# Attention stage: products on the whole array, eight idle products per batch, the last sum one iteration later

### Which function is being tuned?

```python
h = state_space_layers(x)                     # (64, 750, 64) -> (64, 187, 64)
h = h + attention(layernorm(h), ...)          # 4 heads of 16, the change is here
h = h + experts(layernorm(h), ...)            # 16 experts, 2 per token

def attention(inputs, ...):
    x = (inputs - mu) * rsqrt(var + 1e-05) * ln_gamma + ln_beta
    q, k, v = (split_heads(x @ W.T + b) for W, b in ...)
    pos = (rel @ Wpos.T + bpos).reshape(t, t, h, hd)
    qk_score = einsum('bhtd,bhsd->bhts', q + u_bias, k)
    pos_score = einsum('bhtd,tshd->bhts', q + v_bias, pos)
    attn = softmax((qk_score + pos_score) / sqrt(hd), axis=-1)
    ctx = einsum('bhts,bhsd->bhtd', attn, v)
    return ctx @ Wo.T + bo
```

### What was edited?

Operands of the products are widened: `w_q`, `w_k`, `w_v`, `xT`, `xn`, `v` and `probsT` get 128 partitions, with zeros in the new rows; `xT`, `q_v`, `q_u` and `contextT` get 32 more zero columns, so that a window of 128 columns can begin at each tile; `scores` gets a tail for the same reason. The new rows of the outputs are not read. Eight bf16 products of 128x128 by 512 columns of ones (`idle`) are put into each iteration, 14 more ahead of the stage; they write `ps_s`, which is free between the `add` step and the next iteration. The `sum` step becomes a chain of its own, so that it is done in the iteration after, at 5.5, with a semaphore of its own (`added`); the product `context` of the next batch waits for it. GpSimd and VectorE clear the new rows once, ahead of the stage.

```diff
@@ -892,18 +892,22 @@
             ("variance", 1, at + 1.2), ("root", 1, at + 1.4), ("scale", 1, at + 2.4)]
 
 
+START_IDLE = 14
+IDLE = (5.6, 5.7, 8.3, 8.4, 11.1, 11.2, 12.9, 14.0)
 ATTENTION = [
     [("load", 32, 0)],
     normalise(5.6) + normalise(8.3) + [("turn", 1, 13.0), ("affine", 1, 13.9)],
     [("q", 1, 2.9), ("q_out", 1, 4.6), ("rel", 1, 5.4), ("rel_out", 1, 7.3), ("kv", 1, 8.1), ("kv_out", 1, 10.0),
      ("fill", 1, 10.5)],
     [("store_rel", 32, 0), ("load_pos", 64, 3.0)],
-    [(("qk", 0), 1, 0), (("qk", 1), 1, 1.0), ("add", 1, 2.05), ("top", 1, 3.7), ("shift", 1, 5.4)]
+    [(("qk", 0), 1, 0), (("qk", 1), 1, 1.0), ("add", 1, 2.05)] + [(("idle", n), 0, at) for n, at in enumerate(IDLE)]
+    + [("top", 1, 3.7), ("shift", 1, 5.4)]
     + [(("exp", h), 1, at) for h, at in enumerate((5.7, 8.0, 9.0, 11.0))],
     [("inverse", 1, 0), ("divide", 1, 0.2),
      (("probs", 0, 0), 1, 2.0), (("probs_out", 0, 0), 1, 3.0), (("probs", 0, 1), 1, 4.5), (("probs_out", 0, 1), 1, 5.5),
      (("probs", 1, 0), 1, 7.2), (("probs_out", 1, 0), 1, 7.95), (("probs", 1, 1), 1, 9.9), (("probs_out", 1, 1), 1, 10.8),
-     ("context", 1, 11.5), ("context_out", 1, 13.0), ("w_o", 1, 13.95), ("sum", 1, 14.8)],
+     ("context", 1, 11.5), ("context_out", 1, 13.0), ("w_o", 1, 13.95)],
...
-    xn = sb("xn", [HALF, 2, E])
-    xT = sb("xT_att", [E + 2, RING, 2 * HALF])
-    q_v = sb("q_v", [HEADS * ROWS, 2 * HALF])
-    q_u = sb("q_u", [HEADS * ROWS, RING, 2 * HALF])
+    xn = sb("xn", [128, 2, E])
+    xT = sb("xT_att", [128, RING, HALF + 128])
+    q_v = sb("q_v", [HEADS * ROWS, HALF + 128])
+    q_u = sb("q_u", [HEADS * ROWS, RING, HALF + 128])
     kT = sb("kT", [HEADS * ROWS, RING, TOKENS])
...
-    v = sb("v", [HALF, RING, 2, HEADS * ROWS])
+    v = sb("v", [128, RING, 2, HEADS * ROWS])
...
-    scores = sb("scores", [HALF, RING, HEADS, 2, TOKENS])
+    scores_wide = sb("scores", [HALF, RING, HEADS * 2 * TOKENS + 128 - REST])
+    scores = scores_wide[:, :, 0:HEADS * 2 * TOKENS].rearrange("p r (h c s) -> p r h c s", h=HEADS, c=2)
...
-    probsT = sb("probsT", [HALF, 2, HEADS, 2, HALF])
-    contextT = sb("contextT", [HEADS * ROWS, 2 * HALF])
+    probsT = sb("probsT", [128, 2, HEADS, 2, HALF])
+    contextT = sb("contextT", [HEADS * ROWS, HALF + 128])
+    filling = sb("filling", [128, 512], BF16)
...
-            elif k == 5 and name == "sum":
-                dve.wait_ge(output_done, before)
+            elif k == 6 and name == "sum":
+                dve.wait_ge(output_done, count_through(chains, 5, b))
 
                 if due(32 * turn):
                     dve.wait_ge(stored[place], 32 * turn)
                 dve.tensor_tensor(result[:, place, :, :].rearrange("p c e -> p (c e)"), ps_c[0:HALF, 256:256 + 2 * E],
                                   residual[:, place, :, :].rearrange("p c e -> p (c e)"), ALU.add)\
-                   .then_inc(output_done, 1)
+                   .then_inc(added, 1)
...
     @block.gpsimd
     def _(pool):
+        pool.memset(xT[:, :, :], 0.0)
+        pool.memset(filling[:, :], 1.0)
+        pool.memset(q_v[:, 2 * HALF:], 0.0)
+        pool.memset(q_u[:, :, 2 * HALF:], 0.0)
+        pool.memset(contextT[:, 2 * HALF:], 0.0).then_inc(padded, 1)
...
     @block.tensor
     def _(pe):
         pe.wait_ge(weights_in, 16 * 9)
+        pe.wait_ge(padded, 1)
+
+        def fill_wait():
+            pe.matmul(ps_s[:, 0, :], filling[:, 0:128], filling[:, :], start=True, stop=True)
+
+        for _ in range(START_IDLE):
+            fill_wait()
         pe.wait_ge(ones, 1)
...
+        def whole(c):
+            return slice(c * HALF, c * HALF + 128)
...
                     a = c * HEADS * REL
-                    last = pe.matmul(ps_q[0:HALF, a:a + HEADS * REL], q_v[:, tile(c)],
+                    last = pe.matmul(ps_q[:, a:a + HEADS * REL], q_v[:, whole(c)],
                                      p_pos[:, :, :].rearrange("p h r -> p (h r)"), start=True, stop=True)
                 last.then_inc(project_done, 1)
...
-                    last = pe.matmul(ps_s[0:HALF, h, c * TOKENS:(c + 1) * TOKENS], q_u[head(h), place, tile(c)],
+                    last = pe.matmul(ps_s[:, h, c * TOKENS:(c + 1) * TOKENS], q_u[head(h), place, whole(c)],
                                      kT[head(h), place, :], start=True, stop=True)
                 last.then_inc(score_done, 1)
+            elif name[0] == "idle":
+                if name[1] == 0:
+                    pe.wait_ge(score_done, before)
+                fill_wait()
             elif name[0] == "probs":
                 _, c, half = name
                 pe.wait_ge(output_done, before)
-                a, keys = half * HALF, HALF if half == 0 else REST
                 for h in range(HEADS):
-                    last = pe.transpose(ps_t[0:keys, tile(h)], scores[:, place, h, c, a:a + keys],
+                    a = (2 * h + c) * TOKENS + half * HALF
+                    last = pe.transpose(ps_t[:, tile(h)], scores_wide[:, place, a:a + 128],
                                         ident[0:HALF, 0:HALF])
                 last.then_inc(output_done, 1)
...
             elif name == "context":
 
 
                 pe.wait_ge(output_done, before)
-                for half, keys in ((0, HALF), (1, REST)):
+                if due(count := count_through(chains, 6, b - 1)):
+                    pe.wait_ge(added, count)
+                for half in range(2):
                     for h in range(HEADS):
-                        last = pe.matmul(ps_c[head(h), 0:2 * HALF], v[0:keys, place, half, h * ROWS:(h + 1) * ROWS],
-                                         probsT[0:keys, half, h, :, :].rearrange("p c t -> p (c t)"),
+                        last = pe.matmul(ps_c[head(h), 0:2 * HALF], v[:, place, half, h * ROWS:(h + 1) * ROWS],
+                                         probsT[:, half, h, :, :].rearrange("p c t -> p (c t)"),
                                          start=half == 0, stop=half == 1)
                 last.then_inc(output_done, 1)
             elif name == "w_o":
                 pe.wait_ge(output_done, before)
                 for c in range(2):
-                    last = pe.matmul(ps_c[0:HALF, 256 + c * E:256 + (c + 1) * E], contextT[:, tile(c)], w_o[:, :],
+                    last = pe.matmul(ps_c[:, 256 + c * E:256 + (c + 1) * E], contextT[:, whole(c)], w_o[:, :],
...
```

More of the change, by code:

```diff
@@ L905 @@
      (("probs", 1, 0), 1, 7.2), (("probs_out", 1, 0), 1, 7.95), (("probs", 1, 1), 1, 9.9), (("probs_out", 1, 1), 1, 10.8),
-     ("context", 1, 11.5), ("context_out", 1, 13.0), ("w_o", 1, 13.95), ("sum", 1, 14.8)],
+     ("context", 1, 11.5), ("context_out", 1, 13.0), ("w_o", 1, 13.95)],
+    [("sum", 1, 5.5)],
     [("store", 32, 0)]]
@@ L1013, in attention @@
     ident = sb("ident_att", [128, 128])
-    w_q = sb("w_q", [E + 2, 2, HEADS * ROWS])
-    w_k = sb("w_k", [E + 1, HEADS * ROWS])
-    w_v = sb("w_v", [E + 1, HEADS * ROWS])
+    w_q = sb("w_q", [128, 2, HEADS * ROWS])
+    w_k = sb("w_k", [128, HEADS * ROWS])
+    w_v = sb("w_v", [128, HEADS * ROWS])
     w_o = sb("w_o", [HEADS * ROWS, E])
@@ L1052, in attention @@
     ones = sem("att_ones")
+    padded = sem("att_padded")
     constant = sem("att_constant")
@@ L1055, in attention @@
     encoding_out = sem("encoding_out")
-    normal_done, project_done, skew_done, score_done, output_done = \
-        [sem(name) for name in ("normal_done", "project_done", "skew_done", "score_done", "output_done")]
+    normal_done, project_done, skew_done, score_done, output_done, added = \
+        [sem(name) for name in ("normal_done", "project_done", "skew_done", "score_done", "output_done", "added")]
     loaded = [sem(f"loaded_att{p}") for p in range(RING)]
@@ L1097, in do @@
                 scored = fixed(sp, count_through(chains, 4, b - RING))
-                output = fixed(sp, count_through(chains, 5, b - RING))
+                output = fixed(sp, count_through(chains, 6, b - RING))
                 sp.wait_ge(skew_done, written)
@@ L1103, in do @@
                     sp.wait_ge(score_done, scored)
-                    sp.wait_ge(output_done, output)
+                    sp.wait_ge(added, output)
                 for c in range(2):
@@ L1113, in do @@
                 first, second = halves(attended[b])
-                sp.wait_ge(output_done, count_through(chains, 5, b))
+                sp.wait_ge(added, count_through(chains, 6, b))
                 sp.dma_start(first, result[:, place, 0, :]).then_inc(stored[place], 16)
@@ L1125, in _ @@
         act.wait_ge(weights_in, 16 * 9)
+        act.wait_ge(padded, 1)
         act.wait_ge(encoded, 1)
@@ L1138, in do @@
                     act.wait_ge(project_done, count)
-                act.activation(xT[0:E, place, :], ps_x[0:E, 0:2 * HALF], ACT.Identity,
+                act.activation(xT[0:E, place, 0:2 * HALF], ps_x[0:E, 0:2 * HALF], ACT.Identity,
                                scale=affine[:, 0:1], bias=affine[:, 1:2]).then_inc(normal_done, 1)
@@ L1145, in do @@
```

(33 more changed lines are left out.)

### Where does the old version spend its time?

One profiled execution on the slowest core, in us unless ns is written; L12 is line 12 of the kernel. 1 busy time (PEld: TensorE's weight loads), 2 busy tenths in 40 slices (PEclk: granted clock), 3 DMA queues, 4 the chain that ended last, 5 costly groups with the idle time before them and its releaser, 6 DMA issues. The chain is left out here.

```text
span 8972.2 us, 129302 instructions
## 1 busy us (share of the span) xinstructions
PE 6765.0 (75%) x43074; PEld 2730.9 (30%) x43074; DVE 7239.1 (81%) x7063; ACT 5487.0 (61%) x11302; POOL 6180.4 (69%) x4103
## 2 busy tenths in 40 slices
PE   5777777777777777777777777777777588878888
PEld 1222222222222222222222222222222266653333
DVE  5788988888888888888888888888887577755555
ACT  4566666666666666666666666666665455543333
POOL 4788888888888888888888888888886533320000
PEclk8677777777777777777777777777777555558898
DMA  5777878878877878877777887787776444430000
GB/s 160 241 266 259 267 262 270 263 267 264 264 264 262 266 267 271 260 265 259 263 262 259 272 267 261 261 266 263 263 262 223 148 115 113 113 101 6 8 7 7
DMA packets 979162, 1937.61 MB, mean 216 GB/s; under 512 B 583752, under 2 KB 666701, under 8 KB 978589
## 3 DMA queue, kind: packets, MB, share of 16 engines
q1 hardware_dynamic: 978589, 1930.46, 66.0%
HBM read 1459.34 MB, written 438.45 MB: 212 GB/s over the span
## 5 line engine op out<-in xcount | busy, mean ns | idle before, releaser
L690 DVE TENSOR_TENSOR_SCAN h<-ps_d,b_x 128x750 f32<-128x750 f32 (+1 forms) x3584 | 5905.9, 1702 | 866.6 <-ACT ps_d L597 392.4
L597 ACT ACTIVATE ps_d<-ps_d,decay 128x750 f32<-128x750 f32 (+2 forms) x6144 | 3483.9, 622 | 2056.5 <-PE ps_d L821 2036.5
L727 POOL TENSOR_TENSOR b_x<-b_x,b_in 128x750 f32<-128x750 f32 x2048 | 3292.4, 1647 | 665.8 <-DMA b_x<-u_rows 491.2
L821 PE MATMUL ps_d<-stack,pick 96*128 96x238 bf16 (+6 forms) x9728 | 2175.0, 337 | 1235.7 <-DVE h L690 1161.0
L730 POOL TENSOR_TENSOR b_x<-b_x,b_in 128x750 f32<-128x750 f32 (+1 forms) x1536 | 2475.0, 1643 | 623.3 <-DMA b_x<-u_rows 621.5
L850 PE MATMUL ps_y<-h,c_out 128*32 128x256 f32 x21504 | 2052.2, 471 | 550.1 <-DVE h L690 327.7
L821 PEld LDWEIGHTS ps_d<-stack,pick 96*128 96x128 bf16 x9728 | 744.5, 106 | 2947.8 <-DVE h L690 1945.1
L615 ACT ACTIVATE y_sb<-ps_y 128x512 f32<-128x512 f32 (+1 forms) x1408 | 828.2, 588 | 226.4 <-PE ps_y L850 216.2
L850 PEld LDWEIGHTS ps_y<-h,c_out 128*32 128x32 f32 x21504 | 503.7, 121 | 1432.5 <-ACT y_sb L615 527.0
L1644 POOL TENSOR_TENSOR root_ffn<-root_ffn,power_ffn 125x3 f32<-125x3 f32 x32 | 27.2, 851 | 707.5 <-DVE root_ffn L993 707.5
L1607 DVE TENSOR_TENSOR weighted<-ps_m,active 128x375 f32<-128x375 f32 x512 | 257.5, 545 | 303.3 <-ACT active L1489 301.2
(11 more groups left out here) (158 smaller groups left out, 5646.7 us busy)
## 6 DMA issues: line engine op xcount, KB each, us to landing
b_x<-u_rows SPq DMA_DIRECT2D x1536, 750.0 KB, 5.6
y_scratch<-y_sb SPq DMA_DIRECT2D x384, 768.0 KB, 7.0
b_x<-u_rows SPq DMA_DIRECT2D x256, 748.0 KB, 5.8
spread<-rel_sc SPq DMA_DIRECT2D x128, 423.0 KB
y_scratch<-y_sb SPq DMA_DIRECT2D x128, 384.0 KB, 4.7
pos<-spread SPq DMA_DIRECT2D x128, 280.5 KB
stack<-part SPq DMA_DIRECT2D x96, 187.5 KB, 5.5
y_nat<-y_scratch SPq DMA_DIRECT2D x1024, 12.0 KB, 4.0
```

The costliest lines, as they stand in the source:

```text
L597: last = act.activation(d, d, ACT.Exp, scale=decay[:, stage, e:e + 1])
L690: dve.tensor_tensor_scan(h[:, g % 2, place * wide:(place + 1) * wide], ps_d[:, d_slot(stage, s), 0:wide], b_x[:, slot, half:half + wide], ...
L727: last = pool.tensor_tensor(b_u, b_u, b_in[0][:, 0:n], ALU.mult)
L821: last = pe.matmul(to[:, a:b], pick[:, r, :], stack[stage][:, q, a - j * n:b - j * n], start=True, stop=True)
```

### What were the times without the change?

| | |
|---|---|
| median of 3 runs | 8974.37 us (8934.39 to 8977.53) |
| the profiled execution: its own time | 8974.32 us |
| its span | 8972.2 us |
| mean granted TensorE clock | 0.754 |
| TensorE busy | 6765.0 us (75%) |
| VectorE busy | 7239.1 us (81%) |
| ScalarE busy | 5487.0 us (61%) |
| GpSimd busy | 6180.4 us (69%) |

### Did it help?

Change in run time: -0.64%.

The changed kernel takes 8910.98 us (median of 11 runs, 8891.69 to 8937.47), the kernel before 8972.41 us (median of 11, 8934.39 to 8987.96). The ratio is 0.9936, 95% interval 0.9923 to 0.9948: about 57 us faster by the ratio, 61 by the medians, where 132 were forecast. The profiled execution has a span of 8908.9 us and a mean granted clock of 0.792 (before 0.754).

What follows compares the result with a forecast made beforehand. TensorE at 1.2 GHz was taken to pace the attention stage, afterwards the VectorE and ScalarE loop at 11.9 us a batch: 2.3 x 64 = 147 us gained, less about 12 us for setup and slow stretches, giving 8,840 us, range 8,785 to 8,990.

Steps and rivals of the forecast that it cites:

- The clock rises: Attention stage: full products and eight idle ones hold 2.4 GHz in most stretches; idle products add at most 2.7 us a batch.
- TensorE no longer sets the pace: Attention stage: at 2.4 GHz TensorE needs 9 to 11 us a batch, so the loop through VectorE and ScalarE paces.
- Moving the sum removes the wait: VectorE, attention stage: the 2.86 us wait for the last product goes; the inverse could start when the exponentials end.
- Each operation keeps its length: Attention loop through VectorE and ScalarE: timed from the old kernel's rows, the next inverse 11.5 us after the sum before ended.
- 11.9 us a batch: Attention stage: length of a batch paced by the loop through VectorE and ScalarE, 11.5 us plus hand-overs.
- The base: Attention stage before the change: 14.19 us on each of 64 batches, from which 2.3 us a batch were to be gained.
- The other side: Attention stage: clock stays at 0.5, idle products add up to 5.3 us, about 17 us a batch, 9,155 us; slower: chance 0.14.

### Why was the prediction wrong?

The measured outcome, 0.64% faster, has two causes of nearly the same size. Step by step from the kernel before, the mean of a batch was 13.87 us; 13.47 with the moved sum alone; 13.15 with the idle products as well; 13.04 with the widened products too, which is the changed kernel. So 0.40 us came from taking the sum out of the loop, and 0.43 from the idle (0.32) and the widened products (0.11), with which the granted clock went from 0.56 to 0.92. Each is the mean of one trace. Over 63 steps that is 52 us. The forecast was a gain of 2.3 us a batch, from 14.19 to 11.9. Of the 1.46 us that are missing, 0.70 are a wait and a slowed multiply that stayed in the loop, 0.44 a floor that was put too low, and 0.32 a start that was put too high.

**The clock rises.** Forecast: full products and idle ones hold 2.4 GHz in most stretches, by analogy with the experts stage. Right: the granted clock went from 0.56 to 0.92 in the stage. The reason was half right. With the idle products and narrow products it was 0.85; with widened products and no idle ones 0.66 to 0.70, and that kernel's batches (13.51 us) were no shorter than those of the moved sum alone. The idle products were taken at no more than 2.7 us a batch; in the changed kernel two in a row take 0.6 us and one alone 0.38, by my estimate 2.6 us for three pairs and two single ones, so this term held. The Trainium skill, page "TensorE: Matmul & The Clock Gate", section "What's actually happening", says that the gate is set by "how busy the PE has been recently". The traces do not bear that out if busy means the busy share of the profile: the kernel before was busy 174 of 200 us at 0.56, the changed one 155 of 200 at 0.92. What about the products sets the clock stays open.

**TensorE no longer sets the pace.** Forecast: at 2.4 GHz it needs 9 to 11 us of a batch. Measured: 155.21 us of 200, or 10.1 us of 13.04. As a sum of work that held. But single products of TensorE still stand in the loop: the last product of a batch under the next heading, and the score products further below.

**Moving the sum removes the wait.** This is the step that failed. The forecast said that with the sum gone the inverse could start when the exponentials end. But the inverse (VectorE's reciprocal of the sums of exponentials, the first step of the next batch's output chain) waits on the same semaphore as the sum did, at a count that holds the last product of the batch before. So the wait, 2.86 us in the kernel before, was handed over and not removed: with the sum moved and nothing else, the inverse waited 2.2 us a batch. In the changed kernel it still waited 1.37 us for that product. With a semaphore of their own for inverse and multiply, the batch fell from 13.04 to 12.41 us and the kernel to 8879.27 us. The wait could be read from the source: every step of the output chain on VectorE waits for the steps before it in that chain, those of the batch before too.

**Each operation keeps its length.** This step failed too. The forecast took the loop's operations at their lengths of before. But in a shorter batch the multiply (VectorE, behind the inverse) comes to lie beside GpSimd's four operations that fill the edges of the relative scores: it took 2.34 us instead of 1.74, and the last fill operation 1.89 instead of 0.58. With three of the four fill operations left out the multiply took 1.71 us, and a batch 12.35 instead of 13.04. In one batch of the changed kernel the multiply began at 7407.81 while the third fill operation ran. The fourth was begun at 7408.47, 0.66 us later. The multiply ended at 7410.08, 1.61 us after the third had made way (alone it takes 1.71), and the fourth at 7410.53, 0.45 us after the multiply (alone 0.58). So the two engines very nearly took turns. The Trainium skill, page "SBUF — State Buffer", section "SBUF: two separate sides", says so of a GpSimd operation that reads SBUF and a VectorE operation with two inputs in SBUF: "The shared pair is an exclusive lock, not a bandwidth split". The trace agrees to 0.10 us for the multiply and 0.13 for the fourth fill operation. It agrees as well where the multiply begins one fill operation earlier, in the kernel with the freed inverse: there the third fill operation takes 2.70 us, not 1.25, and the fourth is short again (0.61 us). The add, of whose inputs one lies in PSUM, where TensorE writes its products, began at 7410.00 beside the last half microsecond of the fill and took 1.70 us, as in the kernel before.

The two costs do not add. With either one taken away the batch is 12.41 or 12.35 us, with both 12.34, so together they are worth 0.70 us, and neither alone can be called the cause of the shortfall. A part of this can also be the clock, which was 0.95 to 1.00 in these three kernels and 0.92 in the changed one.

**11.9 us a batch.** The forecast took as its floor a loop through VectorE and ScalarE alone, with 0.4 us for hand-overs. Even with both costs taken away a batch took 12.34 us, 0.44 more: there the add waits for the score products of TensorE and begins 0.22 to 0.26 us after they end. That wait was put at nothing.

**The base.** 14.19 us was read from one batch at 1.2 GHz and used for all 64. The mean was 13.87, since some batches ran partly at the higher clock. That mis-sized term is 0.32 x 64 = 20 us of the 147 forecast; the 1.14 us by which a batch stayed above 11.9 are 73 us more. What is left, 54 us, is close to the 52 us that the stage gave.

**The other side.** The slow case, idle products on top of a clock that stays at 0.5, did not come about: even beside narrow products they raised the clock to 0.85. Its price was also added wrongly: 12.4 and 5.3 us are 17.7 us a batch, not 17, and the kernel would then have been near 9,200 us. The direction of the forecast came true, but by the clock and by a sum out of the loop; the early start of the inverse, on which its size rested, did not come.

### What carries over to other kernels?

When a step is moved to get a wait out of the loop, look at what the next step on the same engine waits for: a counting semaphore shared by a chain hands the same wait on. When a loop gets shorter, list which operations of VectorE and GpSimd with their inputs in SBUF (the memory of the operands) will now lie side by side, and price them anew. When one wait is taken out of a loop, ask which engine's work ends last in its place. Take the pace of a loop from the first and last of all its turns, not from one.

### What did the runs show of the hardware?

Eight idle bf16 products of 128x128 by 512 columns in each batch raised the granted clock of the stage from 0.56 to 0.85 beside narrow products, and from between 0.66 and 0.70 to 0.92 beside the widened ones. They shortened the batch although they added work to TensorE (about 2.6 us, the estimate above): 13.47 to 13.15 us. The widening without them gave 0.66 to 0.70 and no time.

A VectorE multiply with both inputs in SBUF (1.71 us alone) and GpSimd operations that read SBUF nearly took turns where they met: the multiply took 2.34 us in the mean, and the fill operation that it met grew from 0.58 to 1.89 us, or in another kernel from 1.25 to 2.70.

The state-space stage, which the change does not touch, ended at times up to 36 us apart in eight traces (last scan begun at 7066.1 to 7102.5). A change of half a per cent of this kernel is read more safely from the stage's own rows than from one execution's time.
